# One conv-attention block with a Fourier mixer and a quantised FFN: a twiddled 49 x 64 transform, a paired MLP and a moved FFN

## The chip, the cores and the metric

One core of one Trainium2 chip runs the whole program. The metric is the device time of one execution in microseconds (us).

## What is computed

The input x is 32 x 48 x 56 x 56 (images, channels, rows, columns), float32. A first block does windowed attention and then an MLP over the channels; a second one works on the 3136 tokens of each image. From the reference, cut to what matters here:

```python
h = _conv1x1(_bn(x, gamma2, beta2), mlp_w1, mlp_b1)      # 48 -> 192, batch norm over all images
h = gelu(h, approximate=False)
x = x + _conv1x1(h, mlp_w2, mlp_b2)                      # 192 -> 48

t = _to_tokens(x)                                        # 3136 tokens x 48 channels
h = relu(_bn(einsum('bnc,hc->bnh', _ln_t(t), w1)))       # 48 -> 96
X = fft.fft(h, axis=1, norm='ortho')                     # over the 3136 tokens
xr = relu(X.real * rd - X.imag * idg + rb)
xi = relu(X.imag * rd + X.real * idg + ib)
y = fft.ifft(xr + 1j * xi, axis=1, norm='ortho').real
t = t + _bn(einsum('bnh,ch->bnc', y, w2))                # 96 -> 48
t = t + _L1_ffn_ref(_ln_t(t))                            # 48 -> 192 -> 48, operands rounded to fp8 e5m2
```

## The kernel before

Three parts follow each other: statistics of x, the attention (to about 1096 us), and the rounds, which are what the change touches. In the rounds two images are worked on at a time, one on partitions 0 to 63 and one on 64 to 127 (48 channels each, row 48 of each half a constant-one row); there are 16 such pairs. Tokens go in 7 chunks of 448.

A pair takes three rounds, and a round holds three pairs: the front pair `f`, the mid pair `m` and the tail pair `t`. `rounds` calls `body(f, m, t)` 18 times, 14 of them with all three pairs. The front pair goes through the MLP, the layer norm of the mixer (tiles marked A), the mixer's first product and the first transform; the mid pair through the second transform, the gates, the product with `wa2` and the two inverse transforms; the tail pair through its layer norm (tiles marked F), the FFN and the store. The order of the work is written out by hand in the `body` of each engine, in matching stages. I count five, by what TensorE does:

1. second transforms and gates 0 to 6 of the mid pair, beside the tail pair's layer norm F;
2. the MLP of the front pair and the FFN of the tail pair, beside gates 7 to 13;
3. the front pair's layer norm A beside the mid pair's inverse transform over 49 points (`idft2`);
4. `mixer_in`, the front pair's product with `wa1`;
5. the front pair's first transform (`dft1`) beside the mid pair's last inverse transform (`idft1`), and the residual.

Each engine runs its instructions in the order written. PSUM has 8 banks; the lists `side` (6 banks) and `mid` (2 banks) say which tile uses which bank after which, and a product waits in `free` until the tile before it in its bank has been read.

Names and lines that matter. All products of the rounds are issued by the helper `mm` (L1006), so all have that line in the profile. The transform over 3136 = 64 x 49 points is the prime-factor kind, without twiddles: tokens are taken in steps of 49 and 64 out of `two_periods`, a buffer with the tokens twice over (L818 on GpSimd and L963 on ScalarE make the copy). `mixer_in` loads 64 columns of weights from it, each 49 numbers from the next. `idft2` loads 33 columns, each 48 numbers from the next. After the last transform ScalarE scatters y into `two_periods` (L979, each number 49 from the next), GpSimd clears it ahead of that (L827); VectorE adds its first half to the tokens (`residual`, L1279) and GpSimd its second (L832). The MLP's input is normalised on ScalarE (`mlp_in`, L845). Its hidden layer has 192 units: units 0 to 127 of each image take a product with 64 rows of weights (the two images lie in different rows of the array), units 128 to 191 of both images one product with 128 rows, half of them zeros:

```python
for b in range(2):
    mm(bank_of["up", HB * k + b][:, 0:CH], w("w1", own)[:, 0:128], xn[own, k % 2, :])
mm(bank_of["up", HB * k + 2][:, 0:CH], w("w1")[:, 128:256], xn[:, k % 2, :])
```

The FFN (`ffn_up`, `ffn_hidden`, `ffn_down`, `ffn_out`) takes for each chunk three fp8 products, three copies to float16 on ScalarE (L907), six operations on VectorE (L1258 and L1262, three times) and three more products; `y16` holds one chunk, so a copy waits until VectorE has cast the chunk before it. In a layer norm TensorE centres (`centre`), ScalarE squares (L857), TensorE averages (`variance`), ScalarE takes logarithm and exponential (`rstd`, L865 and L868), VectorE multiplies (`layernorm`, L1204 for A, L1208 for F). GpSimd adds the FFN's output (L804) and copies the block's input from `tokens_front` to `tokens_tail` (L813), where it waits for the residual.

Of the kernel before, what the change touches and what calls it, by code (L numbers as in the profile page):

```python
# [34 lines left out]
N1, N2 = 64, 49  # L35
K1 = N1 // 2 + 1
# [4 lines left out]
H_T = [(s, min(5, N2 - s)) for s in range(0, N2, 5)]  # L41
A_T = [(s, min(7, MH - s)) for s in range(0, MH, 7)]
X_T = [(s, min(5, K1 - s)) for s in range(0, K1, 5)]
T_T = [(s, min(10, K1 - s)) for s in range(0, K1, 10)]
Z_T = [(s, min(10, C - s)) for s in range(0, C, 10)]
Y_T = [(s, min(7, N2 - s)) for s in range(0, N2, 7)]
NX, NT, NZ = len(X_T), len(T_T), len(Z_T)


XR = 5  # L50
# [4 lines left out]
A_D = len(A_T) - 6  # L55
LAG = 2
T_OF = [NT * (m // NX) + (m % NX) // 2 for m in range(2 * NX)]
T_LAST = {n: max(m for m in range(2 * NX) if T_OF[m] == n) for n in range(2 * NT)}

T_AFTER = {m: [n for n in range(2 * NT) if T_LAST[n] + 3 == m] for m in range(2 * NX)}  # L60

T_LATE = [n for n in range(2 * NT) if T_LAST[n] + 3 >= 2 * NX]
BESIDE_LN = [[("z", 0)], [("z", 1)], [("t", n) for n in T_LATE]] + [[("z", n)] for n in range(2, 7)] + [[]]
Z_LATE = range(7, 2 * NZ)


W_COLS = dict(wq=64, wk=64, wv=96, wp=64, w1=256, w2=192, wa1=192, wa2=C, fw1=128 * HB, fw2=128 * HB,
              a1g=MH, a1b=MH, a1m=MH, a1v=MH, a2g=C, a2v=C,
              proj_b=1, g1=1, b1=1, g2=1, b2=1, mlp_b2=1, rd=1, idg=1, rb=1, ib=1,
              bn2g=1, bn2b=1, bn2m=1, bn2v=1, fb1=HB, fb2=1)  # L70
C_COLS = dict(cen=128, avg=128, pair=128, ident=128, ones=32, qmask=2, kmask=2, f1=2 * 2 * K1, f2=2 * N2, i1=2 * N2, i2=N1,
              padone=1, lneps=1)

# [8 lines left out]

W_AT, W_N = offsets(W_COLS)
C_AT, C_N = offsets(C_COLS)

# [13 lines left out]
def build(nc, x, wpack, cpack, out):  # L99
# [8 lines left out]
    xm_pair = xm_dram.rearrange("(i b) c n -> i b c n", b=2)  # L108
    out_pair = out.rearrange("(i b) c h w -> i b c (h w)", b=2)

    ctx = ExitStack()
    with ctx:
# [18 lines left out]
        def w(name, p=slice(0, 128)):  # L131
            a, n = W_AT[name]
            return wsb[p, a:a + n]

# [107 lines left out]
        cp_s = step("tokens_moved", NCH, 1)  # L242
        up_in = step("mlp_in_ready", NCH, 1)
# [444 lines left out]
        with ExitStack() as part:  # L688
# [25 lines left out]
            def layernorm_tiles(ln, stream):  # L714
                for n in range(NCH + LAG):
                    if n < NCH:
                        side.append(("xc" + ln, n, ln_s[ln], n, stream, n % 4))
                    if n >= LAG:
                        side.append(("var" + ln, n - LAG, ve_s[ln], n - LAG, stream, 4 + n % 2))
# [741 lines left out]
```

## Time and profile before

| what | value |
|---|---|
| median of 3 runs | 3314.78 us (3313.95 to 3318.06) |
| the profiled execution's own time | 3318.35 us |
| its span, first to last instruction | 3316.6 us |
| mean granted TensorE clock | 0.978 |
| TensorE busy | 2918.0 us (88%) |
| ScalarE busy | 2211.1 us (67%) |
| VectorE busy | 2150.2 us (65%) |
| GpSimd busy | 789.0 us (24%) |
| first product of the rounds | 1112.43 us from the start |
| start of the first round with three pairs | 1306.56 us |
| start of the first round without a front pair | 3181.30 us |

The profile is of one execution. The last two rows bound 14 rounds with three pairs. Each float32 product shows as two records in the trace, each fp8 product as one; the end of a product is modelled, so the step from one start to the next tells more than a duration.

### The profile page before, as it was taken

What the parts mean: (1) busy time and instruction counts of PE and PEld (TensorE: products, weight loads), DVE (VectorE), ACT (ScalarE), POOL (GpSimd) and SP (SyncE); (2) the same over time, 40 slices, a digit from 0 to 9 for tenths busy, and PEclk for the clock granted to TensorE, in tenths of its full rate; (3) what the DMA queues carried; (4) which work ended last, traced back from release to release, by engine and by line L of the source; (5) the groups of instructions that cost most, each with busy time, mean ns of one, the idle gap of its engine ahead of it and who ended that gap; (6) DMA issues with size and microseconds to landing.
All of it is one profiled execution on the core that took longest, in us unless ns stands there. A gap on an engine that the chain in (4) does not pass through costs nothing.

```text
span 3316.6 us, 118416 instructions
## 1 busy us (share of the span) xinstructions
PE 2918.0 (88%) x48232; PEld 2114.2 (64%) x48232; DVE 2150.2 (65%) x4050; ACT 2211.1 (67%) x4561; POOL 789.0 (24%) x837
## 2 busy tenths in 40 slices
PE   0089999999999789989999899899998999999987
PEld 0067777777777367567576675665756757657574
DVE  3568888888888344664755746647567475584666
ACT  0067777777777555775766757758677577685764
POOL 3022222222222402122221221222212212222123
PEclk9999999999999889999999999999999999999998
DMA  6822222222222100100101001010010010100000
GB/s 118 134 55 65 61 64 65 60 65 65 61 64 64 33 6 12 31 8 25 30 2 31 14 19 30 4 29 20 13 31 12 21 30 2 31 16 17 20 7 25
DMA packets 145984, 121.42 MB, mean 37 GB/s; under 512 B 106016, under 2 KB 139808, under 8 KB 144032
## 3 DMA queue, kind: packets, MB, share of 16 engines
q1 hardware_dynamic: 137504, 98.03, 13.7%
q0 software_dynamic: 8192, 19.28, 1.8%
q8 instruction: 213, 3.49, 0.4%
q14 instruction: 75, 0.61, 0.1%
HBM read 78.70 MB, written 38.54 MB: 35 GB/s over the span
## 4 chain that ended last, share of the span: by engine, by line
PE 34%; ACT 13%; DVE 12%; issue 4%; POOL 3%; DMA 0%; DVEq 0%; ACTq 0%; POOLq 0%; SPq 0%
PE bank L1006 34%; DVE tokens_tail L1279 4%; ACT gate_t L880 3%; ACT var_rstd L865 2%; POOL two_periods L827 2%; ACT gate_u L889 1%; DVE gate_t L1226 1%; DVE gate_u L1222 1%; DVE ffn_hidden L1262 1%; ACT ffn_y L907 1%; DVE ffn_y L1258 1%; ACT two_periods L979 1%; DVE gated L1236 1%; ACT squares L857 1%; ACT mlp_in L845 1%
## 5 line engine op out<-in xcount | busy, mean ns | idle before, releaser
L1006 PEld LDWEIGHTS bank<-constants,dft 113*96 113x96 f32 x2112 | 230.7, 177 | 145.3 <-issue 76.0
L804 POOL TENSOR_TENSOR out_chunk<-tokens_tail,ffn_o 128x448 f32<-128x448 f32 x112 | 116.4, 1039 | 863.2 <-DVE ffn_o L1267 863.2
L1006 PE MATMUL bank<-constants,dft 113*96 113x98 f32 x2112 | 239.1, 263 | 54.7 <-DVE gate_t L1226 43.9
L1320 DVE COPY dft<-bank 128x462 f32<-128x462 f32 x128 | 82.0, 640 | 303.9 <-PE bank L1006 303.9
L620 DVE TENSOR_REDUCE max<-bank 98x16 f32<-98x784 f32 x256 | 248.3, 970 | 43.2 <-PE bank L539 43.2
L623 DVE TENSOR_TENSOR shifted<-bank,max 98x784 f32<-98x784 f32 x256 | 249.9, 976 | 32.8
L880 ACT ACTIVATE gate_t<-bank,weights 96x245 f32<-96x245 f32 (+1 forms) x448 | 218.1, 540 | 78.9 <-PE bank L1006 78.9
L1006 PE MATMUL bank<-mlp_in,weights 64*128 64x448 f32 (+1 forms) x672 | 230.5, 602 | 45.5 <-DVE tokens_front L1251 29.1
L425 POOL TENSOR_TENSOR x_mid_group<-proj_out,x_residual 128x392 f32<-128x392 f32 x128 | 129.6, 1012 | 562.0 <-DVE proj_out L644 558.5
L1006 PEld LDWEIGHTS bank<-constants,mixer_out 98*33 98x33 f32 x6144 | 201.1, 155 | 93.1 <-issue 76.1
L857 ACT ACTIVATE squares<-bank 128x448 f32<-128x448 f32 x224 | 120.3, 537 | 189.2 <-PE bank L1006 189.1
L465 ACT ACTIVATE probsT<-bank 113x392 f32<-113x392 f32 x512 | 229.8, 510 | 17.4 <-PE bank L550 5.3
L539 PEld LDWEIGHTS bank<-k,q 64*98 64x98 f32 x4096 | 204.1, 163 | 43.3 <-issue 43.1
L550 PE MATMUL bank<-constants,shifted 98*128 98x98 f32 x2048 | 228.7, 255 | 1.6 <-DVE shifted L623 1.6
L1006 PE MATMUL bank<-constants,mixer_out 98*33 98x49 f32 x6144 | 215.2, 226 | 15.3 <-DVE idft L1272 8.0
L1006 PEld LDWEIGHTS bank<-wa,gated 96*98 96x98 f32 x2112 | 199.7, 171 | 44.6 <-DVE gate_t L1226 35.3
L1204 DVE SCALAR_TENSOR_TENSOR two_periods<-bank,constants,var_rstd 128x448 f32<-128x448 f32 x112 | 76.6, 684 | 226.7 <-ACT var_rstd L868 226.7
L539 PE MATMUL bank<-k,q 64*98 64x98 f32 x4096 | 221.7, 255 | 2.0 <-ACT k L449 0.8
L1006 PE MATMUL bank<-wa,gated 96*98 96x48 f32 x2112 | 205.3, 253 | 18.0 <-DVE gate_t L1226 17.7
L1006 PE MATMUL bank<-squares,constants 128*128 128x448 f32 x448 | 208.8, 560 | 12.2 <-ACT var_rstd L865 12.1
L851 ACT ACTIVATE mlp_hidden<-bank 128x448 f32<-128x448 f32 x336 | 168.1, 555 | 68.5 <-PE bank L1006 68.3
L1006 PE MATMUL bank<-mlp_hidden,weights 128*64 128x448 f32 (+1 forms) x672 | 205.0, 560 | 0.0
(126 smaller groups left out, 6593.4 us busy)
## 6 DMA issues: line engine op xcount, KB each, us to landing
x_stats_in<-x_dram SPq DMA_DIRECT2D x32, 588.0 KB, 10.3
x_group<-x_dram SPq DMA_DIRECT2D x256, 73.5 KB, 2.6
x_residual<-x_dram SPq DMA_DIRECT2D x256, 73.5 KB, 1.9
x_mid<-x_mid_group POOLq DMA_DIRECT2D x256, 73.5 KB, 2.1
xmid_chunk<-x_mid SPq DMA_DIRECT2D x224, 84.0 KB, 2.1
out_dram<-out_chunk SPq DMA_DIRECT2D x224, 84.0 KB, 1.9
weights<-weights_dram SPq DMA_DIRECT2D x1, 1121.0 KB, 5.3
constants<-constants_dram SPq DMA_DIRECT2D x1, 471.0 KB, 8.4
```

The lines of the kernel that those rows point to most:

```text
L425: nc.gpsimd.tensor_tensor(xm[:, o, :], xt[:, o, :], res[:, e, :], ALU.add)\
L465: nc.scalar.activation(pt[PROW, e, r, :, b, :, :].rearrange("p h w t -> p w h t"), T[r][PROW, 0:2 * W4 * WT].rearrange("p (w h t) -> p w h ...
L539: ins = nc.tensor.matmul(psum[0:2 * WT, 2 * b + r, n * 2 * WT:(n + 1) * 2 * WT], q[own, e, b, n, :, :].rearrange("p h t -> p (h t)"), k[ow ...
L550: ins = nc.tensor.transpose(T[r][:, n * 2 * WT:(n + 1) * 2 * WT], p[0:2 * WT, b, r, n, :, :].rearrange("p s t -> p (s t)"), c("ident")[0:2 ...
L620: nc.vector.tensor_reduce(top, src, AX.X, ALU.max).then_inc(mxs.sem, 1)
L623: nc.vector.tensor_tensor(p[0:2 * WT, b, :, :, :, 0:WT].rearrange("p r w s t -> p r (w s) t"), src, top.unsqueeze(3).to_broadcast([2 * WT, ...
L804: nc.gpsimd.tensor_tensor(ob[:, k % 2, :], xb[:, tok], o16[:, k % 2, :], ALU.add)\
L851: nc.scalar.activation(hid[:, k % 2, j, :], bank_of["up", HB * k + j][:, 0:CH], ACT.Gelu)\
L857: nc.scalar.activation(sq[:, n % (LAG + 1), :], bank_of["xc" + ln, n][:, 0:CH], ACT.Square)\
L880: nc.scalar.activation(tr[:, n % TR, j, 0:cnt * N2].rearrange("p (k f) -> p k f", f=N2), xr[:, :, 0, :], ACT.Identity, bias=w(bi, slice(0, ...
L1006: return nc.tensor.matmul(dst, lhs, rhs, start=start, stop=stop)
L1279: nc.vector.scalar_tensor_tensor(xb[:, tok], ring[:, tok], c2o[:, :], xb[:, tok], ALU.add, ALU.add).then_inc(c1_s.sem, 1)
```

## The change

The transform becomes 3136 = 49 x 64 with twiddles: the first transform is over 49 points (25 of them kept, real and imaginary), and the second, over 64, has the twiddles multiplied into its constants, which now differ from point to point and come from a new input of 3.2 MB (`forward_twiddles`, `inverse_twiddles`). No copy of the tokens twice over is needed: layer norm A writes each token to its place in `mixer_tokens`, and y goes from PSUM to the tokens in the residual. The tiles change: `mixer_in` 64 pairs of products (49), `dft1` 96 pairs with 64 columns of weights and 50 moving (49 and 66), second transform 50 products of 128 moving columns (66 of 98), `mixer_out` 50 pairs with 64 columns of weights (66 single ones with 98), `idft2` 48 groups of four with 25 columns of weights (96 pairs with 33), `idft1` 64 pairs on 64 rows each (49 pairs on 97). There are 13 gate tiles (14).

The batch norm ahead of the MLP is folded into its weights once, so `mlp_in` goes. Units 128 to 191 of two chunks share their products: four of 64 rows x 64 columns, one for each image and chunk, in different quarters of the array. The FFN's chunks 0 to 5 move from stage 2 to stage 3, chunk 6 into stage 4. The block's input is stored to DRAM in stage 2 (`keep`) and fetched into `tokens_tail` a round later (`fetch`), in place of GpSimd's copy; VectorE's residual waits for it.

Cut to its core:

```diff
-N1, N2 = 64, 49
-K1 = N1 // 2 + 1
+NA, NJ = 49, 64
+K1 = NA // 2 + 1
+NQ = 2 * K1
...
-A_T = [(s, min(7, MH - s)) for s in range(0, MH, 7)]
+A_T = tiles_of(MH, 10)
...
-A_D = len(A_T) - 6
+A_D = len(A_T) - 4
+F3 = 6
+F4_UP = {1 + 4 * (k - F3): k for k in range(F3, NCH)}
+F4_DOWN = {1 + 4 * (k + 1 - F3): k for k in range(F3 - 1, NCH)}
...
+            def hidden_of(k):
+                if k == NCH - 1:
+                    return range(3 * k, 3 * k + 3)
+                return range(3 * k, 3 * k + 2) if k % 2 == 0 else range(3 * k - 1, 3 * k + 3)
+            def downs(n):
+                if n == NCH + 1:
+                    return [NCH - 1]
+                return [n - 3, n - 2] if n % 2 and n > 2 else []
...
+                def keep(f, k):
+                    sp.wait_ge(x1_s.sem, x1_s.done(f, k))
+                    for b in range(2):
+                        sp.dma_start(x1_pair[f, b, :, k * CH:(k + 1) * CH], xa[64 * b:64 * b + C, k * CH:(k + 1) * CH])\
+                            .then_inc(x1_st, 16)
+                def fetch(m, t, k):
+                    if t is not None:
+                        sp.wait_ge(out_s.sem, out_s.done(t, k))
+                    sp.wait_ge(x1_st, 32 * NCH * (m + 1))
+                    for b in range(2):
+                        sp.dma_start(xb[64 * b:64 * b + C, k * CH:(k + 1) * CH], x1_pair[m, b, :, k * CH:(k + 1) * CH])\
+                            .then_inc(x1_in, 16)
...
-                            nc.gpsimd.tensor_copy(xb[:, tok], xa[:, tok]).then_inc(cp_s.sem, 1)
...
-                        nc.gpsimd.memset(ring[:, :], 0.0).then_inc(hole_s.sem, 1)
...
-                def mlp_in(f, k):
...
+                    elif k % 2:
+                        free("up", here[2])
+                        free("up", here[3])
+                        for half in range(2):
+                            for b in range(2):
+                                own = slice(64 * b, 64 * b + 64)
+                                ins = mm(bank_of["up", here[2 + b]][64 * half:64 * half + 64, 0:CH],
+                                         w("w1", own)[:, 128 + 64 * b:192 + 64 * b],
+                                         xmi[own, (k - 1 + half) % XR, :])
...
                     for n in range(NCH + LAG):
                         if m is not None:
                             for kind, k in BESIDE_LN[n]:
                                 (mixer_out if kind == "t" else idft2)(m, k)
                         if f is not None and n < NCH:
                             centre("A", f, n, x1_s, xa)
+                        if t is not None and n < F3:
+                            ffn_up(t, n)
                         if f is not None and n >= LAG:
                             variance("A", f, n - LAG)
+                        if t is not None and 0 < n < F3:
+                            ffn_down(t, n - 1)
...
-                        ins = nc.vector.scalar_tensor_tensor(ring[:, n * CH:(n + 1) * CH], src, c("padone"), r,
+                        ins = nc.vector.scalar_tensor_tensor(ln[:, :, CA * n:CA * n + CA],
+                                                             src.rearrange("p (a j) -> p j a", j=NJ), c("padone"),
+                                                             r.rearrange("p (a j) -> p j a", j=NJ),
                                                              ALU.add, ALU.mult)
...
+                    dve.wait_ge(y_ps.sem, y_ps.done(m, n))
+                    nc.vector.scalar_tensor_tensor(
+                        tok, bank_of["y", n][:, 0:cnt * NA].rearrange("p (j a) -> p a j", a=NA), c2o[:, :], tok,
+                        ALU.add, ALU.add).then_inc(c2_s.sem, 1)
...
+                    if m is not None:
+                        dve.wait_ge(x1_in, 32 * NCH * (m + 1))
+                        residual(m, 0)
...
+                pe.wait_ge(s_tw, 32)
+                pe.wait_ge(s_fold, 5)
                 rounds(pe, body)
```

TensorE's order in stage 2, for two chunks of the MLP, before (`mlp_in` and `mlp_hidden` are the up and down products of the MLP, `ffn_in` and `ffn_hidden` those of the FFN, `dft` the second transform, `gated` the product with `wa2`):

```order
L1006 MATMUL bank<-mlp_in,weights 128x448 x3
L1006 MATMUL bank<-constants,dft 96x98 x5
L1006 MATMUL bank<-ffn_hidden,fw_e5m 128x448 x3
L1006 MATMUL bank<-mlp_hidden,weights 128x448
L1006 MATMUL bank<-mlp_hidden,weights 64x448 x2
L1006 MATMUL bank<-ffn_in,fw_e5m 128x448 x3
L1006 MATMUL bank<-mlp_in,weights 128x448 x3
L1006 MATMUL bank<-constants,dft 96x98 x3
L1006 MATMUL bank<-wa,gated 98x48 x10
```

And in the change, where `xmid_chunk` is the MLP's input:

```order
L1015 MATMUL bank<-xmid_chunk,weights 128x448 x2
L1015 MATMUL bank<-forward_twiddles,dft 96x128 x4
L1015 MATMUL bank<-wa,gated 64x48 x16
L1015 MATMUL bank<-xmid_chunk,weights 128x448 x2
L1015 MATMUL bank<-xmid_chunk,weights 64x448 x4
L1015 MATMUL bank<-forward_twiddles,dft 96x128 x4
L1015 MATMUL bank<-xmid_chunk,weights 128x448 x2
L1015 MATMUL bank<-forward_twiddles,dft 96x128 x4
L1015 MATMUL bank<-wa,gated 64x48 x16
L1015 MATMUL bank<-mlp_hidden,weights 64x448 x8
```

The FFN's products have left the stage, and the down products of two chunks come together, behind a tile of `gated`.

VectorE's order in stage 3, before (`idft` is the eviction of `idft2`, `two_periods` the end of layer norm A):

```order
L1204 SCALAR_TENSOR_TENSOR two_periods<-bank,constants,var_rstd 128x448
L1272 COPY idft<-bank 128x49x10
L1204 SCALAR_TENSOR_TENSOR two_periods<-bank,constants,var_rstd 128x448
L1272 COPY idft<-bank 128x49x10
L1204 SCALAR_TENSOR_TENSOR two_periods<-bank,constants,var_rstd 128x448
L1272 COPY idft<-bank 128x49x8
```

And in the change (`mixer_tokens` is the end of layer norm A):

```order
L1321 COPY idft<-bank 128x64x8
L1250 SCALAR_TENSOR_TENSOR mixer_tokens<-bank,constants,var_rstd 128x64x7
L1307 TENSOR_SCALAR ffn_y<-ffn_y,fb 128x448
L1311 CAST ffn_hidden<-ffn_y 128x448
L1307 TENSOR_SCALAR ffn_y<-ffn_y,fb 128x448
L1311 CAST ffn_hidden<-ffn_y 128x448
L1307 TENSOR_SCALAR ffn_y<-ffn_y,fb 128x448
L1311 CAST ffn_hidden<-ffn_y 128x448
L1316 TENSOR_SCALAR ffn_o<-ffn_o,fb 128x448
```

Between two chunks of layer norm A there now stand the seven VectorE operations of an FFN chunk.

## Rows read from the trace of the kernel before

**Rows 1.** Stretches of one round, one per stage; columns: us, busy us (instructions) by engine, clock, DMA.

```profile
1977.95:2006.82 28.87, 24.68 (x150) 16.63 (x150) 23.36 (x53) 24.27 (x54) 6.54 (x5) 0.94 0.00 1
2006.82:2053.03 46.21, 43.14 (x243) 22.28 (x244) 37.49 (x96) 39.55 (x88) 11.12 (x14) 1.00 0.12 33
2053.03:2081.06 28.03, 27.07 (x441) 19.36 (x438) 11.17 (x19) 13.73 (x25) 2.80 (x5) 1.00 0.13 36
2081.06:2092.14 11.08, 11.08 (x202) 11.08 (x200) 0.57 (x1) 5.71 (x9) 0.00 (x0) 1.00 0.01 3
2092.14:2111.54 19.40, 17.04 (x585) 16.77 (x584) 9.33 (x13) 10.39 (x15) 8.77 (x4) 1.00 0.02 3
```

**Rows 2.** The same view: the round without a tail pair, and the one without front.

```profile
1184.11:1306.56 122.45, 110.56 (x1537) 83.42 (x1537) 54.52 (x121) 71.56 (x140) 11.57 (x9) 0.92 0.04 12
3181.30:3272.78 91.48, 73.31 (x914) 57.35 (x915) 67.14 (x157) 54.32 (x120) 25.02 (x22) 0.87 0.05 15
```

**Rows 3.** TensorE in order of time, stage 2: start us, us, what, records.

```profile
2029.21 1.01 PE L1006 MATMUL bank<-constants,dft 113*96 113x98 f32 x10
2030.06 1.85 PE L1006 MATMUL bank<-wa,gated 96*98 96x48 f32 x20
2031.75 0.73 PE L1006 MATMUL bank<-ffn_hidden,fw_e5m 128*128 128x448 fp8e5 x3
2032.32 1.82 PE L1006 MATMUL bank<-mlp_hidden,weights 128*128 128x448 f32 x6
2034.07 0.74 PE L1006 MATMUL bank<-ffn_in,fw_e5m 128*128 128x448 fp8e5 x3
2034.74 1.97 PE L1006 MATMUL bank<-mlp_in,weights 64*128 64x448 f32 x6
2036.55 1.01 PE L1006 MATMUL bank<-constants,dft 113*96 113x98 f32 x10
```

**Rows 4.** TensorE in order of time, in the attention.

```profile
599.65 0.89 PE L514 MATMUL bank<-xn_group,weights 64*64 64x196 f32 x16
600.48 0.94 PE L523 MATMUL bank<-weights,xn_group 128*49 128x48 f32 x32
601.35 0.89 PE L550 MATMUL bank<-constants,shifted 98*128 98x98 f32 x8
```

**Rows 5.** TensorE in order of time, stage 5; idle before and its releaser in brackets.

```profile
2098.95 0.99 PE L1006 MATMUL bank<-constants,idft 97*48 97x64 f32 x28 [1.72 <-ACT two_periods L979]
2099.76 0.98 PE L1006 MATMUL bank<-constants,mixer_in 128*49 128x66 f32 x28
2100.57 0.95 PE L1006 MATMUL bank<-constants,idft 97*48 97x64 f32 x28
```

**Rows 6.** Groups by line, whole span: busy us, mean ns, idle before.

```profile
L865 ACT ACTIVATE var_rstd<-bank,constants 128x448 f32<-128x448 f32 x224 | 141.0, 629 | 30.5 <-PE bank L1006 30.5
L868 ACT ACTIVATE var_rstd<-var_rstd 128x448 f32<-128x448 f32 x224 | 129.3, 577 | 7.1
...
L979 ACT COPY two_periods<-bank 128x448 f32<-128x448 f32 x112 | 104.1, 962 | 128.1 <-POOL two_periods L827 73.5 <-PE bank L1006 54.6
...
L1204 DVE SCALAR_TENSOR_TENSOR two_periods<-bank,constants,var_rstd 128x448 f32<-128x448 f32 x112 | 76.6, 684 | 226.7 <-ACT var_rstd L868 226.7
...
L963 ACT COPY two_periods<-two_periods 128x448 f32<-128x448 f32 x32 | 17.8, 557 | 4.7 <-DVE two_periods L1204 4.7
```

**Rows 7.** VectorE in order of time: two of an FFN chunk's three units.

```profile
2006.31 0.33 DVE L1258 TENSOR_SCALAR ffn_y<-ffn_y,fb 128x448 f16<-128x448 f16 x1
...
2007.05 0.33 DVE L1258 TENSOR_SCALAR ffn_y<-ffn_y,fb 128x448 f16<-128x448 f16 x1
```

**Rows 8.** TensorE in order of time, stage 1.

```profile
1983.98 1.09 PE L1006 MATMUL bank<-constants,dft 113*96 113x98 f32 x10 [2.56 <-DVE gate_t L1226]
```

**Rows 9.** A stretch of stage 1, columns as in Rows 1.

```profile
1986.00:1989.40 3.40, 3.40 (x15) 2.52 (x14) 2.74 (x9) 2.55 (x8) 0.00 (x0) 0.61 0.02 5
```

**Rows 10.** DMA issues by line: KB each, median us to landing.

```profile
weights<-weights_dram SPq DMA_DIRECT2D x1, 1121.0 KB, 5.3
```

More of the change, by code:

```diff
@@ L83 @@
 W_AT, W_N = offsets(W_COLS)
+P_AT, P_N = offsets(P_COLS)
 C_AT, C_N = offsets(C_COLS)
@@ L733, in build @@
+                mlp += [("down", k, x1_s, k, "front") for k in downs(n)]
             side += [tile + ((4, 1, 2, 3, 0, 5)[n % 6],) for n, tile in enumerate(mlp)]
-            layernorm_tiles("A", "front")
-            side += [("h", n, h_s, n, "front", n % 6) for n in range(len(H_T))]
-            side += [("a", n) + ((a_s, n) if n < A_D else (a2_s, n - A_D)) + ("front", n % 6) for n in range(len(A_T))]
+            for n in range(NCH + LAG):
+                if n < NCH:
+                    side.append(("xcA", n, ln_s["A"], n, "front", n % 3))
+                if n >= LAG:
+                    side.append(("varA", n - LAG, ve_s["A"], n - LAG, "front", 5))
@@ new lines, in build @@
+            ffn = []
+            for k in range(NCH + 1):
+                if k < NCH:
+                    ffn += [("fup", HB * k + j, y16_s, HB * k + j, "tail") for j in range(HB)]
+                if k:
+                    ffn += [("fdown", k - 1, o16_s, k - 1, "tail")]
+            side += [tile + (3 + n % 2,) for n, tile in enumerate(ffn)]
+            side += [("h", n, h_s, n, "front", (0, 1, 2, 5)[n % 4]) for n in range(len(H_T))]
+            side += [("y", n, c2_s, n, "mid", 5) for n in range(NY) if n % 3 == 2]
@@ L783, in body @@
                             load(f, k)
+                        for k in range(NCH):
+                            keep(f, k)
+                            if k + XR < NCH:
+                                load(f, k + XR)
                     for k in range(NCH):
@@ L1187, in body @@
                             dft1(f, n)
-                        if m is not None and 3 <= n <= len(Y_T):
-                            idft1(m, n - 1)
+                        if m is not None and n + 2 <= NY:
+                            idft1(m, n + 2)
                     if f is not None:
@@ L1313, in body @@
                             layernorm("A", f, n - LAG)
+                        if t is not None and n < F3:
+                            ffn_hidden(t, n)
+                        if t is not None and 0 < n < F3:
+                            ffn_out(t, n - 1)
+                    for n in range(len(H_T)):
+                        if t is not None and n in F4_UP:
+                            ffn_hidden(t, F4_UP[n])
+                        if t is not None and n in F4_DOWN:
+                            ffn_out(t, F4_DOWN[n])
```

535 lines of the change are left out of this document (263 added, 272 removed).

## The prediction

> **What bounds the kernel now.** I read the stretches of one round first, then TensorE in order of time, then the groups by line. In [rows 1] the reader is to see that the five stages have different limits. TensorE is busy 123.0 of the round's 133.6 us (the sums of the five rows), nearly all of stages 2 to 4; in stage 1 ScalarE has 24.3 of 28.9, and VectorE as much as TensorE all but 1.3. Stage 2 is the longest, 46.2, and full on three engines (43, 37 and 40 us). Stage 3 leaves VectorE and ScalarE idle for half of its 28.0. So work taken from TensorE shortens stages 2 to 5, if what is put in its place doesn't wait longer; and stage 3 has room for the FFN by its sums.
>
> The 14 full rounds take 3181.30 - 1306.56 = 1874.7 us, 133.9 each. The round without a tail pair and the one without a front pair have [rows 2].
>
> **Prices of products.** From start to start in [rows 3]: a second-transform product of 98 moving columns 0.17 us (0.85 for ten records, five products), one with `wa2` 0.169, six records of the MLP 1.75 to 1.81 us. Three products take two slots of time, as two of 64 rows (or 64 columns) run side by side: a slot of 448 columns takes 0.875 down and 0.905 up. [Rows 4]: 16 records, eight products of 64 x 64 with 196 columns, take 0.83 us; a product of 196 columns at the MLP's rate (0.875 x 196/448) would alone take 0.38, so some four run side by side. Four quarters with 448 columns are therefore one slot.
>
> Pairs with narrow weights: [rows 4] 16 products with 49 columns of weights and 48 moving, two side by side, in 0.87 us, 0.109 a pair; [rows 5] a `dft1` pair with 49 and 66 in 0.81/7 = 0.116. The product with `wa2` has 98 columns of weights and only 48 moving, and takes 0.169: the weight load binds, 0.86 ns a column and record. A pair with 64 columns each, as `dft1` and `mixer_out` become, has four loads of 64. Fully side by side that is 0.110, all in turn 0.220; the 49-column pair's 0.109 scaled by 64/49 is 0.142. I take 0.14, since that row is the same kind of pair.
>
> The Trainium skill ("TensorE: Matmul & The Clock Gate", Part 3, The mechanism) says that a weight load overlaps running products only where the row groups differ, which those of the two column halves of such a pair don't. By that rule a pair would cost 0.220 and its products besides. The row disagrees: four loads of 49 at 0.86 are 0.169, and the pair took 0.109. The rule is a rival below.
>
> **Stage by stage.**
>
> Stage 1, 28.9 now. What goes: the stall of 2.56 us [rows 8], since VectorE has no residual left to finish there; the half clock behind it ([rows 9]: 0.61 in the 3.4 us); three FFN copies on ScalarE (0.56 each, [rows 6]); two `mlp_in`. ScalarE's 24.3 less 2.8 for these five, and 1.2 for the first product and its landing: **22.7**. ScalarE is then full, VectorE close behind with gates and layer norm F.
>
> Stage 2, 46.2 now. TensorE's own: up and down take 11 slots each instead of 14, 9.95 + 9.6; 18 second-transform products of 128 columns, 0.17 x 128/98 = 0.222 each, 4.0; three `mixer_out` tiles of 8 pairs, 3.4. That is 27.0. The MLP's 21 hidden tiles on ScalarE, 12 us at a copy's 0.557 [rows 6], and six gates fit beside it, but the order makes TensorE wait: for gate 8, which on ScalarE stands behind the first GELUs and their table load, about 2.0; for gates 9 and 11 ahead of two `mixer_out` tiles, 1.1 + 1.3; for the last GELU, whose buffer the down products of chunks 4 and 5 must have left, 0.6; 0.3 for changes of shape. **32.3**. `mlp_in` costs nothing more. `keep` adds 14 DMA issues on SP, which stands in waits most of the round; its transfers are as large as today's loads of a chunk. The next `load` stands behind the first `keep`, and its chunk is not needed until the sixth up product, 9 us later.
>
> Stage 3, 28.0 now. TensorE's own is 25.5: 14 layer-norm products at 0.8, six tiles of `idft2` at 0.95 (8 groups of 64 moving columns, 0.17 x 64/98 each), 36 fp8 products at 0.19 (0.57 for three, [rows 3]), 1.7 for 10 pairs of `mixer_out` and a change of shape. But a loop through two engines sets the pace. VectorE multiplies chunk n-2 of the layer norm, then does the six operations of FFN chunk n; ScalarE's last copy of chunk n+1 waits for them (`y16` holds one chunk), and the logarithm and exponential of chunk n-1 stand behind that copy; they release the next multiplication. Its length: the multiplication; three units at 0.74 ([rows 7], 2.22 and a landing of 0.1); a copy, 0.45 (0.557 in [rows 6] less its overlap with the next); 0.629 + 0.577 and 0.07 between them [rows 6]. The multiplication takes 0.684 now, but reads the reciprocal deviation with steps of 64 numbers afterwards. No VectorE row has such a read. ScalarE's copies of 448 numbers take 0.557 where they are contiguous and 0.962 where each is written 49 from the last [rows 6]: + 0.4. Bounds 0.68 and 1.1; I take 1.0, near the scattered row. The loop is 5.0. It turns three times, after 11.0 us in which chunks 0 to 2 of the FFN go in (each chunk's third product waits for the first one's copy, as there are only two banks). Then the last three chunks drain, 8.4. Sum **34.4**, so 6.4 longer than now.
>
> The Trainium skill ("SBUF — State Buffer", the note on cachelines) has a cost for each access that enters a new line of 16 bytes. That agrees with the scattered row's 0.962, and would put the multiplication at the 1.1 end: 3190 instead of 3185.
>
> Stage 4, 11.1 now. 64 pairs, 96 moving columns, contiguous weights: 0.165 (the 0.17 of 98 columns), 10.6, against 0.226 for 49 pairs with scattered loads. FFN chunk 6 adds two times 0.57 of products and 1.4 for the third product's wait. Ahead of the stage the drain of layer norm A leaves TensorE idle for about 2.5 us: today's 2.56 was followed by half clock, where 1.72 in [rows 5] was not; 2.0 for that. **15.2**. `fetch` of chunk 6 must land before the residual: down product, copy, bias, GpSimd's sum, two stores, two fetches and their landing end, by my count, some 3 us before it is read.
>
> Stage 5, 19.4 now. 96 `dft1` pairs at 0.14 are 13.4, `idft1` 7.6 for 64 pairs at 0.107 (0.109 x 48/49) and its unpaired ends, 0.6 of issue, 0.4 for changes of shape: **22.0**. At the bounds of the pair, 19.2 or 29.7. The wait for cleared `two_periods` (1.72) and y's copies on ScalarE go; VectorE's residual and copies, each like the 0.684 of [rows 6], hide beside 2.4 us of products a tile.
>
> **The sum.** 22.7 + 32.3 + 34.4 + 15.2 + 22.0 = 126.6, against 133.9: 7.3 a round, 102 in 14. Round without tail (122.5): stage 2 loses some 9, stage 3 about 7, stage 1 four, stages 4 and 5 gain two: -18. Round without front (91.5): -3.6 in stage 1; stage 2 shrinks from 39 to 17, and the FFN and inverse transforms grow from 26 to 34: -17. First round: -5. The last stays. The start gains a load of 3.2 MB ahead of the first product: at [rows 10] rate 15.3 us, 3 of them beside today's wait, +12. Together -130: 3318.35 - 130 = 3188 for the profiled execution, which stood 3.6 above the median: **3185**.
>
> **Rivals.**
> - *The waits are absorbed* (15%): products run ahead wherever a bank is free, and TensorE's own 105 plus today's 10.6 idle make a round of 116. For it: today's kernel has only 10.6 of waits in a fuller order. Against: the loop of stage 3 is a chain, not a queue. 14 x 18 and 38 more: about 3025.
> - *Half clock in stage 3* (6%, slower): TensorE would be idle for about 1.3 of each 5.0 us in small pieces. If the chip answers that with 1.2 GHz, the 25.5 become 51: a round of 144, about 3450. It decides from 9 us a round on. Against: the gap of 1.72 in [rows 5] was not answered so.
> - *Loads in turn* (5%, slower): the rule above; at 0.220 a pair stage 5 grows by 7.7 and stage 2 by 1.9, so a round of 136 and about 3340.
> - *The quarters don't run side by side* (3%): the pairing then does not do what it says, and six slots become 3.3 us each; about 3390. Against: [rows 4].
>
> **Numbers.** The forecast's own case has 71%; its prices at their bounds move a round by 4 us, 56 in all, the loop's lead-in and drain by as much again: 3090 to 3290. To leave out no more than 2 in 10 the range takes the upper half of the first rival: 3050 to 3290. A change under 0.2% (7 us) can't be told from none. Faster 0.86, same 0.02, slower 0.12.
>
> **What would show it.** Stage 3 paced at about 5 us with ScalarE's copy waiting for VectorE; stage 5 longer than 19.4 with `dft1` pairs at 0.14; stage 2 near 32 with waits for gates; the first product near 1124 us. Wrong if rounds are under 118 us, if the clock shows half in the middle of stage 3, or if the residual waits for its fetch.

## The result and the profile after

The changed kernel takes 3275.25 us (3271.28 to 3279.42, four runs) against 3314.36 beside it: a ratio of 0.9882, 95% interval 0.9865 to 0.9899. That is 39 us faster, where 130 were forecast; inside the range, in the direction named, and by less than a third of the size. The profiled executions' spans, 3316.6 and 3273.1, differ by 43.5. From the first product of each part to the next:

| part | before | forecast | after | difference |
|---|---|---|---|---|
| start to the first MLP product | 1112.4 | +12 | 1115.6 | +3.2 |
| first round | 71.7 | -5 | 79.0 | +7.3 |
| round without tail | 122.5 | -18 | 114.6 | -7.8 |
| 14 rounds | 1874.7 | -102 | 1838.2 | -36.5 |
| round without front | 91.5 | -17 | 84.5 | -7.0 |
| last | 43.8 | 0 | 41.1 | -2.7 |

So of the missing 87 us, 65 lie in the full rounds (131.3 each instead of 126.6) and 32 in the first and the partial ones, less 11 that the start and the last round gave back. (The start is loose: over the 16 profiles of the changed kernel and its variants here, the first MLP product stands anywhere from 1111.5 to 1127.0.) Stretches of one round after, in TensorE's order (stages 2, 3, 4, 5 and the next 1), columns as in [rows 1]:

```profile
1989.87:2022.36 32.49, 27.98 (x241) 12.57 (x241) 17.77 (x43) 23.31 (x53) 0.00 (x0) 1.00 0.12 34
2022.36:2061.65 39.29, 27.66 (x487) 14.37 (x486) 24.43 (x57) 23.37 (x46) 5.17 (x5) 1.00 0.19 54
2061.65:2077.92 16.27, 15.95 (x265) 12.94 (x265) 2.68 (x8) 9.83 (x17) 2.07 (x2) 0.80 0.22 60
2077.92:2098.29 20.37, 19.81 (x643) 19.00 (x641) 8.77 (x13) 2.76 (x6) 0.00 (x0) 1.00 0.15 42
2098.29:2122.01 23.72, 21.10 (x156) 13.69 (x157) 18.75 (x46) 21.62 (x49) 0.00 (x0) 1.00 0.01 2
```

Forecast were 32.3, 34.4, 15.2, 22.0 and 22.7. Four stages are within 1.6 us of that, and their misses nearly cancel. (This is one of the longer rounds. Up to its first `dft1` product stage 4 takes 18.20 us here, at a granted clock of 0.82, and 16.73 in a round of 130.6, at 0.90.) Stage 3 is the step that failed: 39.3, with no engine busy for more than 28 of it. Its loop, TensorE in order of time; in brackets the idle time before and its releaser:

```profile
2033.13 0.35 PE L1015 MATMUL bank<-ffn_in,fw_e5m 128*128 128x448 fp8e5 x1 [0.72 <-issue]
...
2036.68 0.99 PE L1015 MATMUL bank<-tokens_front,constants 128*128 128x448 f32 x2 [0.84 <-DVE mixer_tokens L1250]
2037.51 0.54 PE L1015 MATMUL bank<-ffn_in,fw_e5m 128*128 128x448 fp8e5 x2
2038.78 0.35 PE L1015 MATMUL bank<-ffn_in,fw_e5m 128*128 128x448 fp8e5 x1 [0.72 <-issue]
2038.96 0.93 PE L1015 MATMUL bank<-squares,constants 128*128 128x448 f32 x2
...
2042.33 0.99 PE L1015 MATMUL bank<-tokens_front,constants 128*128 128x448 f32 x2 [0.85 <-DVE mixer_tokens L1250]
...
2050.06 0.35 PE L1015 MATMUL bank<-ffn_in,fw_e5m 128*128 128x448 fp8e5 x1 [0.72 <-issue]
...
2061.65 1.84 PE L1015 MATMUL bank<-wa,mixer_tokens 128*49 128x96 f32 x20 [2.42 <-DVE mixer_tokens L1250]
```

The same turn on ScalarE, and on VectorE:

```profile
2037.71 0.54 ACT L884 ACTIVATE squares<-bank 128x448 f32<-128x448 f32 x1 [1.76 <-PE bank L1015]
2038.15 1.54 ACT L934 CAST ffn_y<-bank 128x448 f16<-128x448 f32 x3
2039.93 0.64 ACT L892 ACTIVATE var_rstd<-bank,constants 128x448 f32<-128x448 f32 x1 [0.23 <-PE bank L1015]
2040.60 0.58 ACT L895 ACTIVATE var_rstd<-var_rstd 128x448 f32<-128x448 f32 x1
```

```profile
2041.20 0.98 DVE L1250 SCALAR_TENSOR_TENSOR mixer_tokens<-bank,constants,var_rstd 128x448 f32<-128x448 f32 x1 [1.60 <-ACT var_rstd L895]
```

A turn is 5.64 us (2036.68 to 2042.33; 5.65 by these two rows), and it is another loop than the forecast's: `centre` of chunk n waits for the multiplication of chunk n-3, because the change leaves layer norm A three banks for its centred tile (four before) and one for the variance (two before), the others having gone to the FFN. Behind `centre` stand the FFN's products, the third of them waiting for a copy (the profile calls it issue; it starts as the first of the three copies below ends); behind that the variance of chunk n-2; then logarithm, exponential, and the multiplication that frees the next bank. ScalarE's copies run without a wait (three in 1.54): VectorE and `y16`, which the forecast named, hold nothing up.

In the forecast's own parts, by the third products of FFN chunks 2 and 5 in the rows above: 10.8 us until chunk 2 is in (11.0 forecast), 16.9 for the three turns (15), and 11.6 for the drain of the last three chunks (8.4). So the pace is 1.9 of the missing 4.9 and the drain 3.2. In the drain TensorE waits twice for layer norm A's banks, 0.86 ahead of the last `centre` and 0.82 ahead of the last `variance`; what makes up the rest is open.

The first round shows the same chain with no FFN in it, TensorE again:

```profile
1144.56 0.99 PE L1015 MATMUL bank<-tokens_front,constants 128*128 128x448 f32 x2 [2.43 <-DVE mixer_tokens L1250]
1145.39 0.92 PE L1015 MATMUL bank<-squares,constants 128*128 128x448 f32 x2
1148.74 0.99 PE L1015 MATMUL bank<-tokens_front,constants 128*128 128x448 f32 x2 [2.44 <-DVE mixer_tokens L1250]
```

It is 4.18 us a chunk there, 2.4 of them idle. In the round without a tail pair it is the same: stage 3 takes 29.9 us there, where the forecast has some 21 (28.1 before, less 7). Prices, TensorE in stage 5 and the multiplication's group:

```profile
2079.85 1.37 PE L1015 MATMUL bank<-constants,mixer_in 113*64 113x50 f32 x40
2081.15 1.10 PE L1015 MATMUL bank<-inverse_twiddles,idft 64*48 64x49 f32 x40
2082.18 1.37 PE L1015 MATMUL bank<-constants,mixer_in 113*64 113x50 f32 x40
```

```profile
L1250 DVE SCALAR_TENSOR_TENSOR mixer_tokens<-bank,constants,var_rstd 128x448 f32<-128x448 f32 x112 | 109.3, 976 | 172.3 <-ACT var_rstd L895 170.5
```

Ten `dft1` pairs take 1.30 (0.130 a pair, 0.14 forecast), ten of `idft1` 1.03 (0.107 forecast), the multiplication 0.976 (1.0).

### The profile page after: what moved, and what is told of

The parts are those of the page before. It is cut to its first block, busy times and chain, and to the rows that moved or that the text cites. A ratio compares the mean times of both kernels' runs of the same rounds, so it can differ in the third digit from the quotient of the medians.

```text
span 3273.1 us, 123765 instructions
## 1 busy us (share of the span) xinstructions
PE 2727.3 (83%) x51114; PEld 1883.5 (58%) x51114; DVE 2001.9 (61%) x3862; ACT 2005.7 (61%) x4241; POOL 429.3 (13%) x515
## 4 chain that ended last, share of the span: by engine, by line
PE 37%; ACT 12%; issue 9%; DVE 8%; DMA 1%; POOL 0%; SPq 0%; POOLq 0%; DVEq 0%; ACTq 0%
PE bank L1015 37%; ACT var_rstd L892 3%; ACT gate_t L907 3%; DVE mixer_tokens L1250 2%; DVE gate_t L1274 2%; DVE gate_u L1270 2%; ACT var_rstd L895 2%; ACT gate_u L916 1%; ACT mlp_hidden L878 1%; ACT squares L884 1%; ACT L878 1%; DVE gated L1284 0%; DVE ffn_hidden L1311 0%; DMA inverse_twiddles<-twiddles_dram 0%; DVE ffn_in L1256 0%
## 5 line engine op out<-in xcount | busy, mean ns | idle before, releaser
L1015 PEld LDWEIGHTS bank<-forward_twiddles,dft 128*96 128x96 f32 x1600 | 190.2, 167 | 146.7 <-DVE gate_t L1274 77.5
L1015 PE MATMUL bank<-forward_twiddles,dft 128*96 128x128 f32 x1600 | 223.3, 284 | 38.9 <-DVE gate_t L1274 30.1
L1270 DVE SCALAR_TENSOR_TENSOR gate_u<-bank,weights,gate_t 96x256 f32<-96x256 f32 (+1 forms) x208 | 97.4, 468 | 222.3 <-ACT gate_t L907 221.6
L907 ACT ACTIVATE gate_t<-bank,weights 96x256 f32<-96x256 f32 (+1 forms) x416 | 206.3, 547 | 44.2 <-PE bank L1015 43.2
L1015 PE MATMUL bank<-wa,mixer_tokens 128*49 128x96 f32 x4096 | 194.0, 258 | 38.7 <-DVE mixer_tokens L1250 38.7
L1015 PEld LDWEIGHTS bank<-wa,mixer_tokens 128*49 128x49 f32 x4096 | 184.2, 131 | 64.4 <-DVE mixer_tokens L1250 50.4
L1250 DVE SCALAR_TENSOR_TENSOR mixer_tokens<-bank,constants,var_rstd 128x448 f32<-128x448 f32 x112 | 109.3, 976 | 172.3 <-ACT var_rstd L895 170.5
L1015 PE MATMUL bank<-constants,mixer_in 113*64 113x50 f32 x6144 | 201.2, 223 | 0.7 <-ACT mixer_in L987 0.7
L993 ACT COPY dft<-bank 128x500 f32<-128x500 f32 x64 | 34.4, 537 | 272.9 <-PE bank L1015 271.0
L561 PEld LDWEIGHTS bank<-constants,shifted 98*128 98x128 f32 x2048 | 180.8, 141 | 21.4 <-DVE shifted L634 2.6
L1015 PEld LDWEIGHTS bank<-constants,mixer_in 113*64 113x64 f32 x6144 | 187.8, 138 | 6.6 <-ACT mixer_in L987 0.8
```

The costliest lines, as they stand in the source:

```text
L561: ins = nc.tensor.transpose(T[r][:, n * 2 * WT:(n + 1) * 2 * WT], p[0:2 * WT, b, r, n, :, :].rearrange("p s t -> p (s t)"), c("ident")[0:2 ...
L907: nc.scalar.activation(tr[:, n % TR, j, 0:cnt * NJ].rearrange("p (k f) -> p k f", f=NJ), xr[:, :, 0, :], ACT.Identity, bias=w(bi, slice(0, ...
L1015: return nc.tensor.matmul(dst, lhs, rhs, start=start, stop=stop)
L1250: ins = nc.vector.scalar_tensor_tensor(ln[:, :, CA * n:CA * n + CA], src.rearrange("p (a j) -> p j a", j=NJ), c("padone"), r.rearrange("p ...
L1270: nc.vector.scalar_tensor_tensor(tile(ur, j), xi, col, tile(tr, j), ALU.mult, ALU.add)\
```

## The experiments

All ratios are to the kernel before, in runs beside it; the changed kernel's is 0.9882. A "round" is the time from one round's first second-transform product to the next one's.

**Which loop sets the pace of stage 3.** First the order: variance and logarithm of chunk n-2 ahead of `centre` and `square` of chunk n, on TensorE and ScalarE.

```diff
+                        if f is not None and n >= LAG:
+                            variance("A", f, n - LAG)
                         if f is not None and n < NCH:
                             centre("A", f, n, x1_s, xa)
                         if t is not None and n < F3:
                             ffn_up(t, n)
-                        if f is not None and n >= LAG:
-                            variance("A", f, n - LAG)
```

> Order chain (theory): the changed kernel's stage 3 is paced at 5.64 us a chunk by layer norm A's three banks: centre n waits for multiplication n-3, the two products of the FFN and the third one's wait stand between it and the variance of n-2, and that one releases the next multiplication. With variance and logarithm of n-2 ahead of centre n, VectorE's own 4.3 us (0.98 + 3 x 0.74 + 0.33 + 0.68) should set the pace: stage 3 from 39.3 to 33, 6 us a round, 3185 to 3195 us. FFN banks (rival): the third FFN product waits for a copy because there are only two banks, and that stays: pace about 5.3, 3260 us. y16 (the prediction's loop): its logarithm also comes earlier, so the time falls here too; this run does not tell it from the theory.

3251.86 us, 0.9798 [0.9774, 0.9821]. The waits for the multiplication are gone, but the pace only falls to 5.42:

```profile
2021.92 0.92 PE L1015 MATMUL bank<-tokens_front,constants 128*128 128x448 f32 x2
2022.68 0.54 PE L1015 MATMUL bank<-ffn_in,fw_e5m 128*128 128x448 fp8e5 x2
2024.32 0.35 PE L1015 MATMUL bank<-ffn_in,fw_e5m 128*128 128x448 fp8e5 x1 [1.10 <-issue]
...
2027.34 0.91 PE L1015 MATMUL bank<-tokens_front,constants 128*128 128x448 f32 x2
```

The theory's size fell, and the rival's (FFN banks) held: the third product now waits 1.10 for a copy that stands behind the exponential and the square. Most of the gain is in the first round (65.4 instead of 79.0) and the one without a tail (110.2 instead of 114.6); full rounds gained 0.3 (stage 3 is 1.0 shorter, stage 4 takes 0.7 of it back). A second loop lay just under the first.

Then the bank: a fourth for the centred tile, taken from `idft2`'s two.

```diff
-                    side.append(("xcA", n, ln_s["A"], n, "front", n % 3))
+                    if n % 4 < 3:
+                        side.append(("xcA", n, ln_s["A"], n, "front", n % 4))
...
-            mid = [tile + ("mid", n % 2) for n, tile in enumerate(mid)]
+            mid = [tile + ("mid", n % 2 if tile[0] != "z" else 0) for n, tile in enumerate(mid)]
+            mid += [("xcA", n, ln_s["A"], n, "front", 1) for n in range(NCH) if n % 4 == 3]
```

> A fourth bank for layer norm A (the inverse transform's tiles keep one of their two), order unchanged. Order chain (theory): centre n no longer waits for multiplication n-3 in the first turn that matters, and the pace falls from 5.64 to the loop through y16 that the prediction had, 5.0: 2.5 us a round, about 3240 us. y16 (the prediction's loop): 5.64 is that loop's real length, nothing changes, 3275 us. FFN banks: nothing changes either.

3282.24 us, 0.9904 [0.9886, 0.9921]: no gain, but not for the rival's reason. ScalarE:

```profile
2037.42 0.53 ACT L936 CAST ffn_y<-bank 128x448 f16<-128x448 f32 x1 [0.21 <-DVE ffn_hidden L1313]
2038.16 0.53 ACT L936 CAST ffn_y<-bank 128x448 f16<-128x448 f32 x1 [0.21 <-DVE ffn_hidden L1313]
```

The pace is 5.02, and ScalarE's copies wait for VectorE: the forecast's loop, at the forecast's length, once the bank no longer hides it. What it gave was lost behind it, as TensorE waited 2.24 us for `idft2`'s only bank, and half clock followed. In the first round and the one without a tail, where no FFN runs in stage 3, the bank brought 13.4 and 4.5 us.

Then `y16` with two chunks, in the changed kernel and (later) with the four banks:

```diff
-            y16 = sb("ffn_y16", [128, HB, CH], f16, at=part)
+            y16 = sb("ffn_y16", [128, 2 * HB, CH], f16, at=part)
...
-                        act.wait_ge(hq_s.sem, hq_s.done(t, n - HB))
+                        act.wait_ge(hq_s.sem, hq_s.done(t, n - 2 * HB if k >= 2 else -1))
```

> y16 holds two chunks instead of one. Order chain (theory): no change, pace 5.64, 3275 us within 0.2%. y16 (the prediction's loop): ScalarE's copies no longer wait for VectorE, pace 4.3, 4 turns of 1.3 us: about 3200 us. FFN banks: no change.

> Four banks for layer norm A with the FFN in stage 3, as before, and y16 for two chunks. With four banks ScalarE's copies waited 0.21 us for VectorE and the pace was 5.02, the length that the prediction gave the loop through y16. Prediction's loop: with two chunks of y16 the pace falls towards 4.5, 3250 us or less. Rival: TensorE and ScalarE wait for each other just as long (third product for the first copy, logarithm behind the copies), the pace stays near 5.0 and the time at 3282 us.

Alone: 3280.63 us, 0.9896 [0.988, 0.9913], no change, as the theory has it. With four banks: 3249.84, 0.982 [0.9792, 0.9849], 32 us less than four banks alone. The copies no longer wait, and turns of 4.77 stand between turns of 5.0, where TensorE waits for `idft2`'s only bank. So the loop that the forecast named exists, and was second. But it accounts for little of the 32 us: from `centre` 2 to `centre` 6 a round saves 0.27. Most comes from the clock. Stretches from the end of the wait for `idft2`'s bank (2.24 and 2.02 us) to `mixer_in`, four banks alone and with two `y16`, columns as in [rows 1]:

```profile
2044.10:2051.59 7.49, 4.35 (x68) 2.11 (x68) 3.42 (x4) 2.42 (x4) 0.37 (x1) 0.76 0.17 47
2034.64:2040.82 6.18, 3.03 (x68) 1.52 (x68) 3.44 (x4) 2.42 (x4) 0.37 (x1) 1.00 0.21 58
```

Behind the first wait the clock fell to half (0.76 over the stretch), behind the second it did not; stage 4 is 1.5 longer in the first round as well.

Next the split order, which takes the first two FFN products and copies ahead of the `idft2` tile and puts the third behind `centre`:

```diff
+                        if t is not None and n < F3:
+                            ffn_up(t, n, range(2))
                         if m is not None:
                             for kind, k in BESIDE_LN[n]:
...
                         if f is not None and n < NCH:
                             centre("A", f, n, x1_s, xa)
                         if t is not None and n < F3:
-                            ffn_up(t, n)
+                            ffn_up(t, n, range(2, HB))
```

> Two FFN banks are the ring behind the one of the three banks (variance, logarithm, exponential, square, the FFN's first copy, its third product, the down product, an idft2 tile, the next variance: 5.45 us in the run with the variance first). Here the first two products and copies of a chunk are issued ahead of the idft2 tile and the third one after centre, so that its copy is done when its turn comes; variance and logarithm stand before centre and square. Theory: no ring is left, VectorE's own 4.3 to 4.5 us sets the pace, stage 3 is 34.5 instead of 39.3: with the first round (-13) and the one without a tail (-5) 3190 us. Rival: the loop through y16 (5.0, as in the run with four banks) takes over: stage 3 at 36.5, about 3220 us. Rival: it stays at 5.45, 3252 us.

3211.36 us, 0.9686 [0.9669, 0.9702]; a round is 127.4 to 129.4, the pace 4.99. By its size that was the rival through `y16`, and ScalarE did wait for VectorE (0.56 and 0.21 a turn); but see the run with two `y16` below.

**Other terms.** The multiplication with its reads in order:

```diff
-                                                             src.rearrange("p (a j) -> p j a", j=NJ), c("padone"),
-                                                             r.rearrange("p (a j) -> p j a", j=NJ),
+                                                             src.rearrange("p (j a) -> p j a", j=NJ), c("padone"),
+                                                             r.rearrange("p (j a) -> p j a", j=NJ),
```

> The multiplication of layer norm A reads its 448 tokens one after the other instead of in steps of 64 and writes as before, so the tokens of each chunk come out in another order; everything else is unchanged. If the step in the reads makes it 0.976 instead of 0.684 us, it goes back to about 0.69, and as it stands in the chain that sets the pace, each of the seven turns and the end are 0.29 shorter: 2 us a round, 3243 us. If it is the scattered write, it stays at 0.976 and 3275 us. If the multiplication is not on the chain, it gets shorter and the time stays.

This run leaves the tokens of a chunk in another order, so its result is not the block's, and only its time counts. 3254.23 us, 0.982 [0.9803, 0.9838]; its line (ns, least, median and most):

```profile
L1250 DVE SCALAR_TENSOR_TENSOR mixer_tokens<-bank,constants,var_rstd x112: 682/684/687, 1147.2 to 3086.6; 128x448 f32<-128x448 f32 x112
```

The strided read is the whole of the 0.29, and on the chain: a round is 1.5 us shorter (2 expected), stage 3 in it 37.8.

Two steps of `idft1` ahead of `mixer_in` (in `body`, the two calls move in front of the wait for layer norm A):

> The first two steps of idft1 (30 products, 1.9 us) move from behind mixer_in into the 2.42 us in which TensorE waits for the last multiplication of layer norm A; nothing else changes. Theory: 1.9 us a round come off, and with the gap gone the half clock behind it too (1.5 us in about half of the rounds): 2 to 3 us in 15 rounds, 3230 to 3245 us. Rival: the gap shrinks but the clock falls all the same, 1.9 us a round, 3247 us. Rival: the last tile of z is not copied in time and idft1 waits as long: 3275 us.

3245.28 us, 0.9796 [0.978, 0.9813]. The gap is 0.50 instead of 2.42, and every full round takes 128.7 to 128.9, where the changed kernel's go from 130.6 to 132.5: 1.9 of the mean 2.5 are the products, 0.6 on the mean the half clock that followed the gap (granted 0.82 in stage 4 of the round shown, 0.90 in that of a round of 130.6, 1.00 here). So the forecast's 2.0 for the half clock was too much.

The MLP unpaired (`hidden_of` gives three units a chunk, the third product always 128 rows):

> Units 128 to 191 of each chunk take their own 128-row products again, half of the weights zeros, up and down; the fold and all else stay. By the prediction's price each pair of chunks loses one slot up (0.905) and one down (0.875), 5.3 us a round in stage 2, in 15 rounds 80: 3355 us. Rival: stage 2 waits for gates and the last GELU anyway (5 us a round) and takes part of it up: 3300 us. Rival: the quarters bought nothing: 3275 us.

3411.29 us, 1.0297 [1.028, 1.0315]: slower than the kernel before. TensorE, one chunk up and two chunks down:

```profile
2050.36 1.97 PE L1013 MATMUL bank<-xmid_chunk,weights 64*128 64x448 f32 x6
...
2054.20 3.39 PE L1013 MATMUL bank<-mlp_hidden,weights 128*64 128x448 f32 x12
...
2073.03 3.16 PE L1013 MATMUL bank<-xmid_chunk,weights 64*128 64x448 f32 x6 [1.99 <-DVE tokens_front L1288]
```

Stage 2 is 40.4 instead of 32.5. The slots are near the forecast's (from start to start 3.32 for two chunks down, against 2.54 in pairs), by which 80 us were expected. The rest is waits for the banks of the fuller stage, such as the 1.99, and half clock behind that one: the product took 3.16 instead of 1.97, at a granted 0.57 from 2073 to 2077. So undoing the pairs costs 136 us in this order of the work; if the parts add up, the rest of the change costs some 97.

The split order, `idft1` ahead, and the last variance in bank 1, together, without and with two `y16`:

> The split order of the FFN's products, idft1 ahead of mixer_in, and the last variance of layer norm A in a bank of its own (0.8 us earlier). If the gains add up: 3190 less 35 and 12, about 3145 us. If the stage's VectorE work is the bound and takes up what the others give: about 3190 us.

> The three edits together, and y16 for two chunks besides, which by itself had changed nothing. Theory: with the order chain gone, the loop through y16 sets the 4.99 us pace (ScalarE's copies wait 0.56 and 0.21 for VectorE); two chunks of y16 take it to VectorE's own 4.3 to 4.5, 0.55 us in four or five turns: 2.5 us a round, 37 in 15 rounds, about 3130 us. Rival: ScalarE's wait for the variance product (0.62) keeps the pace at 5.0: 3168 us, no change.

3168.16 us, 0.956 [0.9544, 0.9576]: 64 and 30 less by the two runs above, and 13 more, as 16 last variances of 0.8 would give (no run has that edit by itself). With two `y16` 3173.74, 0.9557 [0.9538, 0.9577], and the pace is 4.99 still:

```profile
1992.66 0.64 ACT L892 ACTIVATE var_rstd<-bank,constants 128x448 f32<-128x448 f32 x1 [1.44 <-PE bank L1017]
1994.87 0.78 PE L1017 MATMUL bank<-ffn_in,fw_e5m 128*128 128x448 fp8e5 x2 [0.73 <-issue]
1995.25 0.97 ACT L934 CAST ffn_y<-bank 128x448 f16<-128x448 f32 x2
```

The second `y16` bought nothing, as the rival had it, so the 4.99 is not that loop: with it ScalarE's copies wait no more, its logarithm waits 1.44 for TensorE, and TensorE 0.73 for a copy behind the square. My reading of the split run was wrong, its number right by coincidence.

**The FFN's place against the banks.** The FFN back in stage 2, `layernorm_tiles("A", "front")` giving layer norm A four banks and two again, stores issued between the keeps. In `body` of TensorE (ScalarE and VectorE alike):

```diff
+                        if t is not None and 0 < n <= NCH:
+                            ffn_up(t, n - 1)
                         if f is not None and 0 < n <= NCH:
                             mlp_up(f, n - 1)
...
+                        if t is not None and n > 1:
+                            ffn_down(t, n - 2)
```

> The FFN goes back into stage 2, all seven chunks, and layer norm A has its four banks and two for the variance again; the stores are issued between the keeps, as they would else stand behind them. MLP in pairs, transform and the block's input in DRAM stay. Theory: the move is what ate the gain. Stage 3 goes from 39.3 back to 28, stage 4 from 16.3 to 12.5, stage 2 from 32.5 to 42 (ScalarE has 38.7 there): a round of 126.6 instead of 131.3, about 3205 us. Rival: TensorE and ScalarE wait for each other in the fuller order as they did before, stage 2 takes 48: 3290 us. Rival (stage 2 has 5 us of waits that the FFN's products fill): 38 us, about 3150.

3147.08 us, 0.9489 [0.9466, 0.9512], 128 less than the change and 58 less than the theory's 3205. The rival's 3150 came out for another reason than it gives: stage 2 is as long as the theory has it, but stage 3 shorter. Stage 3, TensorE:

```profile
1991.47 1.02 PE L1013 MATMUL bank<-tokens_front,constants 128*128 128x448 f32 x2
...
1994.19 1.02 PE L1013 MATMUL bank<-tokens_front,constants 128*128 128x448 f32 x2
...
2009.57 12.42 PE L1013 MATMUL bank<-wa,mixer_tokens 128*49 128x96 f32 x256 [2.71 <-DVE mixer_tokens L1252]
```

`centre` to `centre` takes 2.72 us with no wait, and the stage 23.3 (28 in the theory); stage 2 about 43 (42), a round 122.7. With `idft1` ahead besides:

> The FFN in stage 2 and the first two steps of idft1 ahead of mixer_in, together. Theory: the 2.71 us gap ahead of mixer_in is filled with 1.9 us of products, and mixer_in, which took 12.4 us behind the gap (10.8 at full clock elsewhere), runs at full clock: 1.9 to 3.5 us a round, 3095 to 3118 us. Rival: the z tiles end later against the products here, idft1 waits for the last of them: 3147 us.

```profile
1988.59 10.77 PE L1013 MATMUL bank<-wa,mixer_tokens 128*49 128x96 f32 x256 [0.50 <-DVE mixer_tokens L1252]
```

3106.23 us, 0.9369 [0.9353, 0.9384], the best of these versions; `mixer_in` at full clock, 10.77 instead of 12.42. Then the same place for the FFN with the change's banks, and with one of the two restored (four lines of `side`, `n % 3` or `n % 4`, and `5` or `4 + n % 2`):

> The FFN in stage 2, but layer norm A keeps the three banks and the single one for the variance that the change gave it. Theory: the banks are a cost of their own, as in the changed kernel's round without a tail pair, where no FFN stands in stage 3 and it takes 29.9 us (centre to centre 4.17) against 23.3 with four and two banks: 6.6 us in 16 rounds, about 3250 us. Rival: the banks only matter because the FFN stands between centre and variance; then stage 3 stays at 23 to 25 us and the time at 3150 to 3170.

> The FFN in stage 2; layer norm A has four banks for its centred tile and one for the variance. Theory: the 107 us between four and two banks and three and one come from the centred tile, whose centre n waits for multiplication n-3: nearly all come back, but the last variance waits for the logarithm ahead (0.8 us in 16 rounds): about 3160 us. Rival: the variance's bank is the cost: 3250 us.

> The counterpart: three banks for the centred tile, two for the variance. Theory: about 3240 us. Rival: 3150 us.

| FFN | centred tile | variance | us | ratio | stage 3 |
|---|---|---|---|---|---|
| stage 2 | 4 | 2 | 3147.08 | 0.9489 [0.9466, 0.9512] | 23.3 |
| stage 2 | 4 | 1 | 3170.93 | 0.9563 [0.9547, 0.9579] | 24.0 |
| stage 2 | 3 | 2 | 3233.64 | 0.9761 [0.9739, 0.9784] | 29.2 |
| stage 2 | 3 | 1 | 3254.58 | 0.9818 [0.9801, 0.9834] | 29.9 |
| stage 3 (the change) | 3 | 1 | 3275.25 | 0.9882 [0.9865, 0.9899] | 39.3 |

With three and one, in stage 3 and without an FFN there:

```profile
2039.67 0.99 PE L1017 MATMUL bank<-tokens_front,constants 128*128 128x448 f32 x2 [1.41 <-DVE mixer_tokens L1256]
2040.50 0.92 PE L1017 MATMUL bank<-squares,constants 128*128 128x448 f32 x2
...
2043.85 0.99 PE L1017 MATMUL bank<-tokens_front,constants 128*128 128x448 f32 x2 [1.41 <-DVE mixer_tokens L1256]
```

With the FFN in stage 2 the centred tile's bank is worth 84 to 87 us, 5.9 a round in stage 3 whatever the variance has. The variance's is worth 21 to 24, but only 0.67 a round in stage 3, or 11 in 16 rounds, about the 13 expected; the rest is half clock in more rounds (with four banks and one, stage 2 takes 43.1 instead of 41.5 in half of them). The last step, 21, is the FFN's place with the order of the stores. These prices hold by this path: with the FFN in stage 3 the fourth bank, taken from `idft2`, gained only in the first round and the one without a tail.

## Why the forecast was right in direction and wrong in size

- *Stage 3* failed, at "a loop through two engines sets the pace" and "The loop is 5.0". The forecast lists the moved instructions engine by engine and counts the FFN's two banks, but not that layer norm A gave them up. The loop through three banks is 5.64, and the drain behind it 11.6 instead of 8.4: 39.3 instead of 34.4. The loop I named is real and 5.02 long, but lies beneath it.
- *The first and the partial rounds*: the first two failed by the same omission. They have no FFN in stage 3, and the chain still paces it at 4.18 a chunk; with the variance first the one gave back 13.6, where 12 were missing, and the other 4.4 of 10. In the round without front the residual waits 5.95 us for its fetch, and TensorE 4.90 behind it; the forecast had that as a sign of being wrong, and it is so there alone: half of the 10 us missing there. The other half stays open.
- *Stage 2* came out: 32.5 for 32.3, waits for gates among it; undoing the pairs cost 7.9 us a round there.
- *Stage 5* was 1.6 shorter, the pairs at 0.130. The Trainium skill ("TensorE: Matmul & The Clock Gate", Part 3, The mechanism) lets weight loads overlap running products only where the row groups differ, which would have given 0.220; the measurement decides against it for column halves.
- *Stages 1 and 4* were 1.0 and 1.1 longer in the round shown; stage 4 is 1.5 shorter in about half of the rounds.
- *The start*: 12 was too much. The two loads of twiddles are issued at 1100.8 and 1101.2 and land within 10.0 us, more than 4 ahead of the first product. The 3.2 itself is within the start's spread.
- *The rivals*: waits were not absorbed; the clock is 1.00 in stage 3; loads didn't take turns; the quarters do run side by side.

What stays open: which wait closes the 4.99 loop of the split order was read from its trace, not tried by itself.

## What to carry to other kernels

Work moved beside a pipeline takes its buffers as well as its engine time: count, for each tile kind of the stage it enters, the banks before and after, and follow each chain round to the instruction that frees the bank. Where one loop sets the pace, work out the next ones too, since removing the first gives only the distance to the second. And test the halves of a change apart: here undoing one half cost 136 us, and the rest of the change took most of that back.

## What was not expected of the hardware

VectorE's multiplication pays for its strided reads: with reads in order it took 0.684, as long as before the change [rows 6], though it still wrote runs of seven numbers, 49 from start to start. That is a milder write than ScalarE's scattered one, where each number stands 49 from the last (0.962 against 0.557); no run here has VectorE write so. That the forecast's 1.0 came out was luck: it named the read, but took the size from that write of another engine. Nor do all strided reads cost: the copy of an `idft2` tile (L1321) reads PSUM 64 apart, 512 numbers in 0.68 us, so I take the reciprocal deviation in SBUF to be the dear one; no run here separates the two. It would fit the Trainium skill's note on cachelines ("SBUF — State Buffer"), by which an access that enters a new line costs more.
